# Low parts of h on GpSimd, and raw weight slices called for earlier, in an expert-mixture kernel

**Profiler page.** One profiled execution on the slowest core, in us unless ns is written; L12 is line 12 of the kernel. 1 busy time (PEld: TensorE's weight loads), 2 busy tenths in 40 slices (PEclk: granted clock), 3 DMA queues, 4 the chain that ended last, 5 costly groups with the idle time before them and its releaser, 6 DMA issues.

```text
span 2187.5 us, 27766 instructions
## 1 busy us (share of the span) xinstructions
PE 2168.6 (99%) x9528; PEld 1789.6 (82%) x9528; DVE 1451.0 (66%) x2373; ACT 1185.9 (54%) x2190; POOL 0.2 (0%) x4
## 2 busy tenths in 40 slices
PE   9999899999999999999999999999999999999999
PEld 6888788888888888888888888888888888888887
DVE  8877466676677656766666667665776666765557
ACT  6656455555555555554555555555555455555554
POOL 0000000000000000000000000000000000000000
PEclk9999999999999999999999999999999999999999
DMA  5444743475344733483446634483257435572200
GB/s 215 172 177 176 278 172 140 182 248 216 153 174 163 292 131 122 167 297 157 171 180 219 258 120 170 167 296 151 108 192 275 178 153 192 184 283 91 100 30 39
DMA packets 65789, 393.21 MB, mean 180 GB/s; under 512 B 7472, under 2 KB 7472, under 8 KB 52784
## 3 DMA queue, kind: packets, MB, share of 16 engines
q1 hardware_dynamic: 65504, 390.92, 47.5%
q10 hardware_dynamic: 144, 0.52, 0.1%
HBM read 263.49 MB, written 130.02 MB: 180 GB/s over the span
## 4 chain that ended last, share of the span: by engine, by line
PE 96%; DMA 1%; DVE 1%; ACT 1%; issue 0%; SPq 0%; DVEq 0%; ACTq 0%
PE gu_ps L322 21%; PE gu_ps L324 20%; PE gu_ps L323 20%; PE down_ps L331 12%; PE down_ps L333 12%; PE down_ps L332 12%; DMA stage<-w 1%; ACT xop L431 0%; DVE w_lo L502 0%; ACT h L495 0%; ACT gu_ps L461 0%; DVE stage L502 0%; DVE h_lo L502 0%; DVE u L578 0%; DVE h L620 0%
## 5 line engine op out<-in xcount | busy, mean ns | idle before, releaser
L322 PE MATMUL gu_ps<-xop,w_hi 128*128 128x512 f32 x2016 | 786.7, 390 | 12.5 <-DVE u L606 8.6
L324 PE MATMUL gu_ps<-xop,w_hi 128*128 128x512 f32 x2016 | 784.9, 389 | 0.0
L323 PE MATMUL gu_ps<-xop,w_lo 128*128 128x512 f32 x2016 | 784.8, 389 | 0.0
L606 DVE TENSOR_TENSOR u<-p_sb,gu_ps 128x512 f32<-128x512 f32 x288 | 198.1, 688 | 647.5 <-PE gu_ps L324 646.9
L495 ACT ACTIVATE h<-gu_ps 128x512 f32<-128x512 f32 x288 | 172.3, 598 | 549.0 <-PE gu_ps L324 549.0
L322 PEld LDWEIGHTS gu_ps<-xop,w_hi 128*128 128x128 f32 x2016 | 378.8, 188 | 97.6 <-DVE u L606 9.2
L331 PE MATMUL down_ps<-h_hi,w_hi 128*128 128x512 f32 x1152 | 448.6, 389 | 1.4 <-DVE work L589 0.7
L333 PE MATMUL down_ps<-h_lo,w_hi 128*128 128x512 f32 x1152 | 448.5, 389 | 0.0
L332 PE MATMUL down_ps<-h_hi,w_lo 128*128 128x512 f32 x1152 | 448.4, 389 | 0.0
L324 PEld LDWEIGHTS gu_ps<-xop,w_hi 128*128 128x128 f32 x2016 | 378.8, 188 | 78.9
L323 PEld LDWEIGHTS gu_ps<-xop,w_lo 128*128 128x128 f32 x2016 | 379.0, 188 | 77.7
(11 more groups left out here) (34 smaller groups left out, 526.0 us busy)
## 6 DMA issues: line engine op xcount, KB each, us to landing
xop<-x_scratch SPq DMA_DIRECT2D x32, 3584.0 KB, 13.5
w_scratch<-split SPq DMA_DIRECT2D x128, 576.0 KB, 3.1
w_hi<-w_scratch SPq DMA_DIRECT2D x64, 576.0 KB, 5.2
w_lo<-w_scratch SPq DMA_DIRECT2D x64, 576.0 KB, 7.0
acc_scratch<-out_acc SPq DMA_DIRECT2D x32, 1024.0 KB, 4.9
out_acc<-acc_scratch SPq DMA_DIRECT2D x32, 1024.0 KB
stage<-w SPq DMA_DIRECT2D x72, 384.0 KB, 5.4
x_scratch<-xop SPq DMA_DIRECT2D x4, 3584.0 KB, 13.2
```

Of the source, the lines that this page charges most:

```text
L322: nc.tensor.matmul(out, w_hi[:, s, c], xop[:, x, b, 0], start=first, stop=False, skip_group_check=True)
L323: nc.tensor.matmul(out, w_lo[:, s, c], xop[:, x, b, 0], start=False, stop=False, skip_group_check=True)
L324: return nc.tensor.matmul(out, w_hi[:, s, c], xop[:, x, b, 1], start=False, stop=True, skip_group_check=True)
L606: nc.vector.tensor_tensor(u2[:, n % 2], p7_sb[:], gu_ps[:, BY, :], ALU.add).then_inc(u2_done, 1)
```

**Timings so far.**

| | before |
|---|---|
| time, median of 3 runs | 2188.96 us (2188.58 to 2190.08) |
| profiled execution: its time, its span | 2189.35 us, 2187.5 us |
| TensorE matmul | busy 2168.6 us (99%), 9,528 matmuls |
| TensorE, from 600 to 1200 us | busy 600.00 us, 2,648 matmuls |
| VectorE | busy 1451.0 us (66%) |
| of that, low parts of h (576) | 394.9 us, 686 ns each |
| ScalarE | busy 1185.9 us (54%) |
| GpSimd | busy 0.2 us |
| DMA | 393.21 MB, mean 180 GB/s |
| chain that ended last | PE 96%, DMA 1%, VectorE 1%, ScalarE 1%; the longest piece by far is `stage<-w`, 23.11 us from 203.81 on |

**Task.**

```python
# x: (64, 64, 256) f32; 8 experts and one shared expert; F = 1024, D = 256
def _L0_cond_ref(hidden_states, gating_probs, shared_gate_prob, Wg, Wu, Wd, Sg, Su, Sd):
    h = hidden_states
    g = jnp.einsum('bsd,edf->ebsf', h, Wg)
    u = jnp.einsum('bsd,edf->ebsf', h, Wu)
    expert_outs = jnp.einsum('ebsf,efd->ebsd', jax.nn.silu(g) * u, Wd)
    expert_output = jnp.einsum('be,ebsd->bsd', gating_probs, expert_outs)
    shared = jnp.einsum('bsf,fd->bsd', jax.nn.silu(h @ Sg) * (h @ Su), Sd)
    sg = shared_gate_prob[:, :, None]
    return (1.0 - sg) * expert_output + sg * shared
x = x + _L0_cond_ref(x, fside_Bx8_0, condB_sharedgateprob[:, None], ...)
```

**Change tried.** The low parts of h of all units ahead of the last group are subtracted by GpSimd (560 of the 576 instructions); VectorE keeps those of the last group. SyncE calls for raw slice k one unit after the low parts of slice k-2, when its staging place is free (slices 8 and 9: in units 7 and 8), and ahead of the x loads and stores of that unit; before, it did so one unit ahead of the slice's sums, behind the x store of that unit.

```diff
--- before.py
+++ after.py
@@ -191,6 +191,12 @@
         for k in range(NF, NE * NF):
             for what, n in zip(("sum", "hi", "lo"), prep_units(k)):
                 prepared[what, n] = k
+
+
+        raw_loads = {}
+        for k in range(NF, NE * NF):
+            n = NF - 1 + k - NF if k < NF + 2 else prep_units(k - 2)[2] + 1
+            raw_loads.setdefault(n, []).append(k)
 
         @block.sync
         def _(sp):
@@ -277,12 +283,12 @@
                 if n == 2:
                     for j in range(2 * (NP - 2)):
                         sp.dma_start(x_copy[j // 2, j % 2], x_dram[j + 4]).then_inc(tokens_copied, 16)
+                for k in raw_loads.get(n, ()):
+                    load_raw(k)
                 if 1 <= g < NP - 1 and f == 0:
                     load_whole(g + 1)
                 if 1 <= g < NP and f == 2:
                     store_x(g)
-                if ("sum", n + 1) in prepared:
-                    load_raw(prepared["sum", n + 1])
                 if ("hi", n - 1) in prepared:
                     store_split_hi(prepared["hi", n - 1])
                 if ("lo", n - 1) in prepared:
@@ -496,6 +502,15 @@
                     if g + 1 < NP:
                         hi_tokens(g + 1, f)
 
+        @block.gpsimd
+        def _(pool):
+            for m in range(NU - NF):
+                for t in range(2):
+                    h = (h1, h2)[t]
+                    pool.wait_ge(hhi_done[t], m + 1)
+                    nc.gpsimd.tensor_tensor(h_lo[:, m % 2, t], h[:, m % 2], h_hi[:, m % 2, t].bitcast(F32),
+                                            ALU.subtract).then_inc(hlo_done[t], 1)
+
         @block.vector
         def _(dve):
             def minus(dst, a, b, done):
@@ -564,6 +579,9 @@
             def rest_h(t, m):
                 h = (h1, h2)[t]
                 dve.wait_ge(hhi_done[t], m + 1)
+                if m == NU - NF:
+
+                    dve.wait_ge(hlo_done[t], m)
                 minus(h_lo[:, m % 2, t], h[:, m % 2], h_hi[:, m % 2, t].bitcast(F32), hlo_done[t])
 
             def coef_of(g, t):
@@ -659,18 +677,16 @@
                     lo_raws_first(1)
                     lo_sums(1)
                 if n < NU - NF:
-                    if n > 0:
-                        rest_h(0, n - 1)
                     add_u1(n)
-                    if n > 0:
-                        rest_h(1, n - 1)
                     multiply(0, n)
                     multiply(1, n)
                 elif n < NU - 1:
-                    rest_h(0, n - 1)
+                    if n > NU - NF:
+                        rest_h(0, n - 1)
                     scale_u(1, n)
                     add_u1(n)
-                    rest_h(1, n - 1)
+                    if n > NU - NF:
+                        rest_h(1, n - 1)
                     scale_u(0, n)
                     multiply(0, n)
                     multiply(1, n)
```

**Predicted.** TensorE, busy 99% of the span, was taken to bound the kernel, with VectorE waiting for it. The sum was 2188.96 - 9.7 (unit 27's gap and slow clock) + 0.3 = 2179.5 us, range 2177 to 2185.

**After the run.** The kernel needs nearly the same time, 0.25% less.

| | before | after |
|---|---|---|
| time, median | 2188.58 us (2187.72 to 2190.08, 9 runs) | 2182.78 us (2182.64 to 2184.24, 9 runs) |
| ratio after / before | | 0.9975, 95% interval 0.9965 to 0.9985 |
| profiled span | 2187.5 us | 2182.0 us |

A forecast was written before the change was run, and what follows sets the result against it.

The forecast's parts named there:

- The gap in unit 27: Unit 27's weight sums: TensorE idles 7.71 us for a late raw slice, then loses 1.95 us at lower clock; 9.7 removed.
- The allowance of 0 to 1.5 us: A rest that may come back, as the high part of unit 27's slice then waits for the store queued behind.
- the +0.3 us in the sum: Added in the forecast sum 2188.96 - 9.7 + 0.3 = 2179.5 us, with no derivation given.
- the two transfers named: A load and a store of 3,584 KB each, ahead of unit 27's raw slice, which lands 23.11 us after its call.
- GpSimd's speed and the low parts' slack: GpSimd has 3.7 us for the first low part, 7.48 us a unit for both; one takes 1.4 to 2.1 us.
- The quarter of 4.50 us: GpSimd low part estimated at 1.1 us, a quarter of the skill's 4.50 us for a 2,048-element f32 tensor_tensor.
- The slow case: A GpSimd subtraction takes 4 us, so two set the unit at 8.0 us; some 2325 us in all; slower 0.08.
- The low parts lie off TensorE's path, so moving them gives at most about 1 us: Low parts cost VectorE 395 us in all, off TensorE's path; moving them gives at most about 1 us, in the first units.

**Why the prediction was right in direction and range, and where a step missed.**

**The main cause.** The kernel took 2182.78 us in place of 2188.58 (ratio 0.9975). It works in 288 units; in some of them VectorE makes four sums of a raw weight slice (the weight sums) ahead of its addition u2, for which the unit's last product on TensorE waits. Calling for a raw weight slice ahead of a 3,584 KB store of x closed a gap of TensorE in unit 27, with the slow clock behind it, and gave 10.00 us there. GpSimd's subtractions, which make the low parts of h (h less its rounded high part), gave some 3 to 4 us of it back (3.1 by the medians, 4.2 by the steps in the trace): while GpSimd reads SBUF, VectorE's operations on two SBUF operands stand still, and where these stand ahead of u2, TensorE waits. With the earlier loads alone the kernel took 2179.70 us, with GpSimd's low parts alone 2196.34 us.

**The gap in unit 27: right, and well sized.** The prediction put it at 7.71 us of idleness and 1.95 us of slow clock behind it, 9.7 in all. The traces, laid beside each other, show -10.00 us in that unit; with the loads alone, -10.02 us. The allowance of 0 to 1.5 us for the high part of that slice, which might have had to wait for a store, was not needed, and nor was the +0.3 us in the sum, which the prediction does not derive: no new gap stands behind unit 27. Of the two transfers named, the store alone mattered: with the slice called for in its old unit, behind the load but ahead of the store, the kernel took 2179.35 us.

**GpSimd's speed and the low parts' slack: right.** The prediction allowed 1.4 to 2.1 us for one low part against 3.7 us of slack; it took 1.30 us, below that bound, and TensorE waited for none of GpSimd's low parts. Started later still, behind u2, they took 1.49 us each and the kernel 2179.21 us. The quarter of 4.50 us by the Trainium skill's GPSIMD Engine Reference, 1.1 us, an estimate, was near the measured 1.30 us too. The slow case, 4 us for a low part, did not come.

**"The low parts lie off TensorE's path, so moving them gives at most about 1 us": this is the step that failed.** The sum had no term for what GpSimd does to VectorE. Moving the low parts gave nothing, in the first units either, and cost +1.70 us in unit 11, +1.69 in unit 19, +0.38 in unit 8 and +0.46 in all from unit 28 on. In unit 11 three of the weight sums, 128x128 each, took 3.00 us in place of 0.81 while GpSimd's two subtractions ran, u2 came that much later, and TensorE idled 1.41 us. In unit 8 the same sums took 1.78 us in place of 0.81. The +0.46 us is the same thing, small: in 21 later units the sums took 1.92 to 1.93 us, TensorE's weight load waited some 0.15 us for u2, and 20 of the units lost 0.02 to 0.03 us each. The drift was not there with the loads alone or with GpSimd started behind u2.

**What shows the mechanism.** With GpSimd filling a spare tile at the same moments, which only writes, VectorE's weight sums stayed at 288 ns and the time at 2179.42 us. With GpSimd copying h to the spare tile, which reads one operand, the sums grew from 288 to 336 ns, VectorE's own low parts from 685 to 768 ns, and units 11 and 19 lost 0.22 us each. Additions with one operand in PSUM never grew (686 ns). With GpSimd's subtractions put behind u2, the multiplications of h stretched most (1,043 ns in place of 689), and the loss was gone: what counts is not how much is stopped but whether it stands ahead of something that TensorE waits for.

The Trainium skill, SBUF — State Buffer, section "Who interferes with whom", states that a VectorE instruction with two SBUF inputs contends with a GpSimd instruction that reads SBUF and not with one that only writes. It calls the contention an exclusive lock in which the order of issue decides who blocks. The runs agree on both points: with GpSimd's fills the multiplications stayed at 689 ns, and in the kernel after a multiplication that began at 91.69 us, while GpSimd subtracted until 92.39, took 1.25 us in place of 0.69. By that rule the place to look at ahead of time was the list of VectorE's two-operand instructions that stand between GpSimd's start and u2. The rows for it were in the trace of before: in unit 11 the sums ran from 96.92 to 97.73, and ScalarE rounded the two tiles of h from 96.08 to 97.23.

**Why the total still fell inside the range.** 2179.5 was forecast and 2182.78 measured. The range, 2177 to 2185, had room for a wait that never came and happened to hold a loss of another kind: that is luck. The gain was 5.8 us of the 9.5 forecast.

**The two parts work on each other.** With the old loads, GpSimd's low parts made the kernel 7.9 us slower: in its profiled execution, the longest of four, VectorE waited 0.39 to 1.28 us for a raw slice in five units. The wait came on top of sums that GpSimd stretched, or pushed them further into GpSimd's time (2.87 to 3.02 us in three of the units), and each of the five lost 1.5 to 1.9 us. With the earlier loads none of the five steps is left.

**What to carry to other kernels.**

An engine taken to be free is free only if what it reads does not stop its neighbour: before work goes from VectorE to GpSimd, list the two-operand VectorE instructions that would run beside it, and ask which of them an engine on the critical path waits for. If the collision can't be avoided, one wait can move it: starting GpSimd behind u2 was worth 3.6 us (2182.78 to 2179.21) although the two engines overlap more than in the kernel after (multiplications of 1,043 ns in place of 908). A small load that gates the critical path belongs ahead of a bulk store in the queue; here moving it ahead of that one store gave what calling for it a unit earlier gave (2179.35 and 2179.70 us).

**What the runs showed of the hardware.**

- GpSimd's subtraction of 128x512 f32 took 1.30 us (VectorE: 0.69), its copy 0.62 us and its fill 0.53 us.
- A 128x128 sum of VectorE, 0.29 us alone, took up to 1.40 us beside GpSimd's subtractions: in unit 11 two such sums took 1.38 and 1.37 us, each ending 0.15 us after a subtraction did. There the stop was about as long as GpSimd's instruction (1.36 and 1.33 us), not in proportion to VectorE's own work. The stop goes both ways: GpSimd's subtractions, started behind u2, took 1.49 us on average, and 1.74 us where one began beside a running multiplication of VectorE.
- The 7.7 us gap of TensorE in unit 27 was followed by some 4 us at the lower of the two clock levels, 1.2 GHz (granted 0.50 from 228 to 232 us, matmuls 0.43 us apart, full clock again from 233 us on); it had fallen while TensorE stood idle (granted 0.77 from 224 to 228 us). This added 1.95 us, a quarter, to the price of the gap. The gaps of 1.41 us in units 11 and 19 were followed by none (granted 1.00).
